# A graph network kernel: the first round's products turned edge by edge on ScalarE, and the first attention gathers moved into the degrees

### Which function is being tuned?

```python
def attention(x, qW, kW, vW, rows, cols):          # rows = src, cols = dst
    q = (x[rows] @ qW).reshape(e, 4, 24)
    k = (x[cols] @ kW).reshape(e, 4, 24)
    v = (x[cols] @ vW).reshape(e, 4, 24)
    exp_s = exp(clip(einsum('ehd,ehd->eh', q, k), -10.0, 10.0))
    norms = segment_sum(exp_s, rows)[rows]
    w = exp_s / (norms + 1e-08)
    return x + segment_sum(w[:, :, None] * v, rows).reshape(n, 96)

def convolution(x, src, dst, W_gcn, b_gcn, W_lin, b_lin):
    # self loops are added to src and dst
    h = x @ W_gcn
    deg = segment_sum(ones, dst); dinv = where(deg > 0, rsqrt(deg), 0)
    agg = segment_sum(h[src] * (dinv[src] * dinv[dst])[:, None], dst)
    return mish(agg + b_gcn + x @ W_lin + b_lin)

x = layernorm(x + attention(x, qW, kW, vW, src, dst))
x = layernorm(x + convolution(x, src, dst, W_gcn, b_gcn, W_lin, b_lin))
```

### Which lines change?

In the first round the column of an edge is known to within four (it was five), which makes the one-hots of the near column 64 wide instead of 80. For this, a drift is added to the rank with one more matmul. VectorE makes the products into `values`; ScalarE copies them with the last two dimensions turned, half a chunk at a time, into `by_edge`, in which the 192 values of one edge slice lie together; TensorE reads that. All 128 row one-hots are made whole, for the 392 slices at once, after the first two products; three PSUM banks take turns. In the second round each half has its own buffer of one-hots. The overflow edges are handled inside the degrees, GpSimd issues the gathers of the first six quads there, and SyncE loads the quads' own rows and slots there; attention's pipeline leaves these out.

```diff
-GROUPS, BLOCKS, GROUP_COLS, NEAR = 16, 29, 26, 5
+GROUPS, BLOCKS, GROUP_COLS, NEAR = 16, 29, 26, 4
 WINDOWS = ((0, 47), (21, 84), (48, 108), (76, 108))
+AHEAD = 6
...
-        return min(max(t // 16 - NEAR // 2, 0), CG - NEAR)
+        return min(max((t + 8) // 16 - NEAR // 2, 0), CG - NEAR)
...
-            hot_r = c1.enter_context(nc.sbuf_tensor("src_hot_r", [P, P, HALF], F16))
+            hot_r = c1.enter_context(nc.sbuf_tensor("src_hot_r", [P, P, ET], F16))
             hot_w = c1.enter_context(nc.sbuf_tensor("src_hot_w", [P, NW, HALF], F16))
-            moved = [c1.enter_context(nc.sbuf_tensor(f"src_moved{i}", [P, PARTS, NW, CH], F16)) for i in range(2)]
-            pM = [c1.enter_context(nc.psum_tensor(f"src_pM{i}", [P, 512], F32)) for i in range(2)]
+            values = [c1.enter_context(nc.sbuf_tensor(f"src_values{i}", [P, PARTS, NW, CH], F16)) for i in range(2)]
+            by_edge = [c1.enter_context(nc.sbuf_tensor(f"src_by_edge{i}", [P, CH // 2, PARTS * NW], F16)) for i in range(2)]
+            pM = [c1.enter_context(nc.psum_tensor(f"src_pM{i}", [P, 512], F32)) for i in range(3)]
...
                 def near_hot(h):
                     if h:
                         dve.wait_ge(s_val, PER * h)
                     for w in range(NW):
                         dve.tensor_scalar(hot_w[:, w, :], near16[:, h * HALF:(h + 1) * HALF], float(w), None, ALU.is_equal).then_inc(s_near, 1)
-
-                def values(k):
+                    dve.wait_ge(s_near, NW * (h + 1))
+
+                def product(k):
                     if k >= 2:
-                        dve.wait_ge(s_move, k - 1)
+                        dve.wait_ge(s_turn, 2 * (k - 1))
                     at = (k % PER) * CH
                     for part in range(PARTS):
-                        m = dve.tensor_tensor(moved[k % 2][:, part, :, :], hot_w[:, :, at:at + CH],
+                        m = dve.tensor_tensor(values[k % 2][:, part, :, :], hot_w[:, :, at:at + CH],
                                               val16[:, part, k * CH:(k + 1) * CH].unsqueeze(1).to_broadcast([P, NW, CH]), ALU.mult)
                     m.then_inc(s_val, 1)
 
                 def put(k):
                     c0, c1_ = span(k)
-                    dve.wait_ge(s_move, k + 1)
+                    dve.wait_ge(s_move, 2 * (k + 1))
                     if k:
                         dve.wait_ge(s_put, k)
                     dve.tensor_tensor(places[:, :, c0:c1_], places[:, :, c0:c1_],
-                                      pM[k % 2][:, 0:PARTS * G * (c1_ - c0)].rearrange("p (g c) -> p g c", c=c1_ - c0), ALU.add).then_inc(s_put, 1)
-
-                for h in range(2):
-                    if h:
-                        near_hot(h)
-                        rows_hot(h)
-                    else:
-                        rows_hot(h)
-                        near_hot(h)
-                    dve.wait_ge(s_near, NW * (h + 1))
-                    for k in range(PER * h, PER * (h + 1)):
-                        values(k)
-                        if k:
-                            put(k - 1)
+                                      pM[k % 3][:, 0:PARTS * G * (c1_ - c0)].rearrange("p (g c) -> p g c", c=c1_ - c0), ALU.add).then_inc(s_put, 1)
+
+                near_hot(0)
+                product(0)
+                product(1)
+                for r in range(P):
+                    dve.tensor_scalar(hot_r[:, r, :], row16[:, :], float(r), None, ALU.is_equal).then_inc(s_row, 1)
+                for k in range(2, CHUNKS):
+                    if k == PER:
+                        near_hot(1)
+                    product(k)
+                    put(k - 2)
+                put(CHUNKS - 2)
                 put(CHUNKS - 1)
                 dve.wait_ge(s_put, CHUNKS)
+
+            @block.scalar
+            def _(act):
+
+                for v in range(2 * CHUNKS):
+                    k, at = v // 2, v % 2 * (CH // 2)
+                    act.wait_ge(s_val, k + 1)
+                    if v >= 2:
+                        act.wait_ge(s_move, v - 1)
+                    act.activation(by_edge[v % 2][:, :, :].rearrange("p t x -> p x t"),
+                                   values[k % 2][:, :, :, at:at + CH // 2].rearrange("p a w t -> p (a w) t"), ACT.Copy).then_inc(s_turn, 1)
 
             @block.tensor
             def _(pe):
                 for k in range(CHUNKS):
-                    h = k // PER
                     c0, c1_ = span(k)
-                    to = pM[k % 2][:, 0:PARTS * G * (c1_ - c0)]
-                    if k >= 2:
-                        pe.wait_ge(s_put, k - 1)
+                    to = pM[k % 3][:, 0:PARTS * G * (c1_ - c0)]
+                    if k >= 3:
+                        pe.wait_ge(s_put, k - 2)
                     pe.matmul(to, e.zeros16[:, 0:P], e.zeros16[:, 0:PARTS * G * (c1_ - c0)], start=True, stop=False, skip_group_check=True)
-                    pe.wait_ge(s_row, P * (h + 1))
-                    pe.wait_ge(s_val, k + 1)
-                    for t in range(k * CH, (k + 1) * CH):
-                        o = column0(t) - c0
-                        m = pe.matmul(to.rearrange("p (g c) -> p g c", c=c1_ - c0)[:, :, o:o + NEAR], hot_r[:, :, t - h * HALF],
-                                      moved[k % 2][:, :, :, t - k * CH].rearrange("p a w -> p (a w)"), start=False, stop=t == (k + 1) * CH - 1,
-                                      skip_group_check=True)
-                    m.then_inc(s_move, 1)
+                    pe.wait_ge(s_row, P)
+                    for v in (2 * k, 2 * k + 1):
+                        pe.wait_ge(s_turn, v + 1)
+                        for t in range(v * CH // 2, (v + 1) * CH // 2):
+                            o = column0(t) - c0
+                            m = pe.matmul(to.rearrange("p (g c) -> p g c", c=c1_ - c0)[:, :, o:o + NEAR], hot_r[:, :, t],
+                                          by_edge[v % 2][:, t - v * CH // 2, :], start=False, stop=t == (k + 1) * CH - 1,
+                                          skip_group_check=True)
+                        m.then_inc(s_move, 1)
...
-                hot_r = c1.enter_context(nc.sbuf_tensor("src_hot_s", [P, P, HALF2], F16))
+                hot_r = [c1.enter_context(nc.sbuf_tensor(f"src_hot_s{i}", [P, P, HALF2], F16)) for i in range(2)]
...
-                            if h:
-                                dve.wait_ge(s_tab, 2)
                             for r in range(P):
-                                dve.tensor_scalar(hot_r[:, r, :], rank16[:, h * HALF2:(h + 1) * HALF2], float(r), None, ALU.is_equal)\
+                                dve.tensor_scalar(hot_r[h][:, r, :], rank16[:, h * HALF2:(h + 1) * HALF2], float(r), None, ALU.is_equal)\
...
+            pool.wait_ge(so_idx, 1)
+            pool.indirect_dma_start(ov_rows[:, 0, :], None, e.x[:, :],
+                                    bass.IndirectOffsetOnAxis(ap=ov_idx[:, 0:1], axis=0)).then_inc(so_rows, 16)
+            pool.indirect_dma_start(ov_rows[:, 1, :], None, e.x[:, :],
+                                    bass.IndirectOffsetOnAxis(ap=e.oth_i[:, NB:NB + 1], axis=0)).then_inc(so_rows, 16)
+
+            for s in range(AHEAD):
+                pool.memset(e.ahead.own[s][:, :, :], 0.0).then_inc(s_plain, 1)
+            for s in range(AHEAD):
+                pool.memset(e.ahead.x1r[s][:, :, D + 1:D + 3], 1.0).then_inc(s_plain, 1)
+                pool.memset(e.ahead.x1r[s][:, :, D + 3:R1], 0.0).then_inc(s_plain, 1)
+            for u in range(AHEAD):
+                for j in range(QUAD):
+                    b = u * QUAD + j
+                    pool.indirect_dma_start(e.ahead.dst_rows[u][:, j, :], None, e.x[:, :],
+                                            bass.IndirectOffsetOnAxis(ap=e.oth_i[:, b:b + 1], axis=0)).then_inc(e.ahead.d_rows[u], 16)
+            pool.wait_ge(so_rows, 32)
+            pool.wait_ge(s_plain, 3 * AHEAD)
...
+            pe.wait_ge(so_rows, 32)
+            for k in range(2):
+                m = pe.transpose(bank[0][0:D, k * P:(k + 1) * P], ov_rows[:, k, :], e.ident[:, :])
+            m.then_inc(so_T, 1)
+            pe.wait_ge(so_Tc, 1)
+            pe.matmul(bank[1][:, 0:D], ov_rowsT[:, 0, :], e.q_w[:, :], start=True, stop=True)
+            pe.matmul(bank[1][:, D:3 * D], ov_rowsT[:, 1, :], e.kv_w[:, :], start=True, stop=True).then_inc(so_qkv, 1)
+            pe.wait_ge(so_qkvc, 1)
+            pe.wait_ge(s_zero, 1)
+            for i in range(5):
+                pe.matmul(bank[i][:, 0:QN], zeros[:, 0:P], zeros[:, :], start=True, stop=False, skip_group_check=True)
...
+            sp.wait_ge(s_plain, AHEAD)
+            for u in range(AHEAD):
+                sp.dma_start(e.ahead.own[u][:, :, :], e.x[u * QN:(u + 1) * QN, :].rearrange("(p j) d -> p j d", j=QUAD))\
+                  .then_inc(e.ahead.d_own[u], 16)
+            sp.wait_ge(s_lo_out, 16)
+            for u in range(AHEAD):
+                sp.dma_start(e.ahead.lo_b[u][:, :, :].rearrange("p j n -> p (j n)"),
```

(165 more changed lines are left out.)

28 lines of the change are left out of this document (11 added, 17 removed).

### What did one profiled run look like?

How to read it: one execution, slowest core, us unless ns; L and a number is a source line. 1 busy time by engine, 2 the same in 40 slices (tenths; PEclk the granted TensorE clock), 3 DMA queues, 4 the chain that set the end, 5 groups by cost and what they waited for, 6 DMA issues and landing times. The chain is left out here.

```text
span 1734.5 us, 41401 instructions
## 1 busy us (share of the span) xinstructions
PE 1383.9 (80%) x10402; PEld 1150.7 (66%) x10402; DVE 1378.6 (79%) x5526; ACT 982.0 (57%) x2708; POOL 922.6 (53%) x962
## 2 busy tenths in 40 slices
PE   2389599356479999999999999388888888888883
PEld 2133136255368888888888888377777777777773
DVE  5844634854259999999999999589999999999996
ACT  0000000000237888888888887468787878787785
POOL 2000000000077777777777777277777777777771
PEclk9655556555789999999999999799999999999997
DMA  0000000000034544444544545345555555555552
GB/s 24 3 3 2 0 0 2 7 2 3 9 88 122 126 124 124 126 123 124 126 124 123 126 122 122 93 96 142 134 144 137 142 139 141 138 140 145 136 143 64
DMA packets 115108, 160.14 MB, mean 92 GB/s; under 512 B 25570, under 2 KB 99880, under 8 KB 114994
## 3 DMA queue, kind: packets, MB, share of 16 engines
q1 hardware_dynamic: 85068, 111.89, 22.1%
q0 software_dynamic: 29760, 46.72, 14.7%
q10 hardware_dynamic: 198, 0.60, 0.1%
HBM read 119.60 MB, written 39.92 MB: 92 GB/s over the span
## 5 line engine op out<-in xcount | busy, mean ns | idle before, releaser
L1096 POOL DMA_INDIRECT a_dst_rows<-in_x,src_oth_i x464 | 462.2, 996 | 150.1 <-issue 150.1
L1377 POOL DMA_INDIRECT c_rows<-x_rows,edge_src x464 | 449.2, 968 | 170.8 <-issue 170.8
L804 POOL MEMSET deg_zeros<- 128x432 f16 x1 | 0.5, 457 | 385.6 <-POOLq L440 385.6
L332 PE MATMUL src_pM<-src_moved,src_hot_r 128*128 128x240 f16 x392 | 165.0, 593 | 47.9 <-DVE src_moved L292 47.9
L1530 PE MATMUL c_bank<-ident,c_own_s 108*96 108x108 f32 x928 | 112.4, 265 | 102.4 <-DVE c_hot L1456 56.5
L1533 PE MATMUL c_bank<-c_hot,c_rows 128*96 128x128 f32 (+3 forms) x928 | 181.2, 338 | 0.0
L1147 ACT ACTIVATE a_x1r<-a_hid,a_shift,a_rstd 108x96 f32<-108x96 f32 x464 | 177.3, 455 | 0.1
L1530 PEld LDWEIGHTS c_bank<-ident,c_own_s 108*96 108x96 f32 x928 | 94.6, 165 | 123.5 <-issue 123.5
L1456 DVE TENSOR_SCALAR c_hot<-quad_rows,edge_rel,c_rows 128x188 f32<-128x188 f32 x464 | 150.8, 387 | 30.2 <-DMA c_rows<-x_rows,edge_src 21.7
L1269 PE MATMUL a_pKV<-kv_w,a_dstT 96*128 96x192 f32 x928 | 171.5, 328 | 0.0
L1545 PE MATMUL c_bank<-lin_w,c_ownT 100*108 100x96 f32 x928 | 163.8, 258 | 0.0
(11 more groups left out here) (297 smaller groups left out, 3256.3 us busy)
## 6 DMA issues: line engine op xcount, KB each, us to landing
x_rows<-a_x1r SPq DMA_DIRECT2D x115, 168.8 KB
c_own<-x_rows SPq DMA_DIRECT2D x115, 168.8 KB
c_dinvr<-dinv_rows SPq DMA_DIRECT2D x116, 162.0 KB
a_own<-in_x SPq DMA_DIRECT2D x115, 162.0 KB
out<-c_res SPq DMA_DIRECT2D x115, 162.0 KB
a_lo_b<-lo_rows SPq DMA_DIRECT2D x116, 108.0 KB
a_dst_rows<-in_x,src_oth_i POOLq DMA_INDIRECT x464
c_rows<-x_rows,edge_src POOLq DMA_INDIRECT x464
```

Source lines behind the costliest of these rows:

```text
L332: m = pe.matmul(to.rearrange("p (g c) -> p g c", c=c1_ - c0)[:, :, o:o + NEAR], hot_r[:, :, t - h * HALF], moved[k % 2][:, :, :, t - k * C ...
L1096: pool.indirect_dma_start(dst_rows[s][:, j, :], None, e.x[:, :], bass.IndirectOffsetOnAxis(ap=e.oth_i[:, b:b + 1], axis=0)).then_inc(d_row ...
L1377: pool.indirect_dma_start(rows[s][:, j, :], None, e.x1_rows[:, :], bass.IndirectOffsetOnAxis(ap=e.edge_src[:, b:b + 1], axis=0)).then_inc( ...
```

### How fast was the old version?

| measure | value |
| --- | --- |
| time, median of 3 | 1735.73 us |
| profiled execution, its own time | 1736.21 us |
| its span in the profile | 1734.5 us |
| busy: TensorE matmul, VectorE | 1383.9 us (80%), 1378.6 us (79%) |
| busy: ScalarE, GpSimd | 982.0 us (57%), 922.6 us (53%) |
| 90 to 160 us: TensorE busy, its granted clock | 67.56 of 70 us (166 matmuls), 0.50 |
| 210 to 285 us: TensorE busy, VectorE busy | 73.25, 24.05 of 75 us |
| 600 to 700 us (attention): TensorE, VectorE, ScalarE, GpSimd busy | 98.25, 93.39, 81.59, 76.53 of 100 us |
| VectorE waits for TensorE before it rebuilds the second round's one-hots | 24.3 us |
| GpSimd, idle before its first instruction of the degrees | 385.6 us |

### Faster or slower?

New time over old: 1.0442, so slower.

The changed kernel takes 1811.83 us (median of 4 runs, 1808.39 to 1813.61) where the kernel before took 1734.69 us in the same comparison: a ratio of 1.0442, 95% interval 1.042 to 1.0465. It is 77 us slower, and the range forecast was 1560 to 1640 us.

What follows compares the result with a forecast made beforehand. TensorE bounded the first round before; ScalarE's copies likely would after. 1735.7 - 113 - 19 - 28 = 1576 us, or about 1639 with slow copies; weighed between, 1588 us, 8 in 10 between 1560 and 1640.

Steps and rivals of the forecast that it cites:

- the rate of the copy: First round: ScalarE likely sets the pace, 28 turns of 2,688 elements at 2.2 us, 2.4 with waits, 68 us.
- slow case: First round: at a strided-output copy's 1.7 ns an element, 4.8 us a turn, 134 us; gain about 50, kernel about 1639.
- the dense rate: ScalarE's copy in the first round: about 0.75 ns an element past 0.2 us; held somewhat likelier; first-round gain 113 us.
- The strongest way to a slower kernel: First round: strided ScalarE turns over 10 us each, 280 us of pace for 165, ending near 1745 us; slower 0.02.
- TensorE's matmul on dense columns: First round: with a contiguous operand 192 wide, 0.16 to 0.19 us a matmul, 63 to 75 us in all.
- The start of the stage: First round, before the turns: about 36 us for narrow one-hots (8 us), six products and whole row one-hots (22 us).
- The second buffer in the second round: Second round: a second slot buffer removes the 19.5 us TensorE waited in mid-stage; counted as 19 us.
- The first round's sum but for the rate: First round: about 221 us becomes 36 + 68 + 4 = 108, gain 113 us; about 50 at the slower copy rate.
- moving the overflow edges and the first gathers into the degrees: Degrees to attention: of 32.6 us from the flag to attention's first matmul, about 28 us go.
- attention's steady pace: Attention: unchanged, since TensorE and VectorE are above nine tenths busy there; no gain counted.

### Why was the prediction wrong?

**Main cause.** The change puts 28 copies on ScalarE between VectorE's products and TensorE, and each took 12.1 us, since it writes 2,688 16-bit elements 384 bytes apart, at 4.5 ns each. 26 of them stand end to end for 314 us of the first round and set its pace. The new kernel takes 1811.8 us; with the two loops of this copy exchanged, so that it writes one dense run, it takes 1620.4 us, and with the copy left out, and TensorE reading the products strided as before, 1623.6 us. So the copy costs 188 us, and the rest of the change gains 110 us against the 1733.2 us that the kernel before took beside them.

**The step that failed: the rate of the copy.** The prediction took 2.2 us a turn from a dense 16-bit copy (512 elements in 597 ns), and as its slow case (4.8 us a turn, 1639 us for the kernel) the rate of a copy with a strided output (464 elements in 993 ns, 1.7 ns an element). That row was the right warning, but it writes 32-bit integers at a step of 16 bytes. Timed alone, 32-bit writes cost 1.8 ns an element at every step from 16 to 768 bytes, as that row said, and 16-bit writes cost 4.5 ns from a step of 16 bytes on. The slow rate was carried from 32-bit writes to 16-bit writes, 2.5 times too low, and the dense rate was held likelier with no strided row to bear it out. Even with the better order the turn takes 4.8 us, for the read is then strided at 1.7 ns an element, so the 2.2 us were not to be had in either order. That this is just the 4.8 us of the slow case is luck: there the rate came from a 32-bit write, here it is that of a 16-bit read.

The Trainium skill's page "ScalarE: Activation LUTs", section "Step-by-step: what each stage is for", states one element a cycle, measured as 0.833 ns an element. The dense copies agree with that (0.83 ns); the scattered ones do not. The Trainium skill's page "SBUF — State Buffer", section "Door 1: The DMA port swizzle", ties the loss from strides to 16-byte lines, and gives 8 bf16 elements as the step that is still free. The measurement differs for ScalarE's writes: 16-bit writes at steps of 2, 4 and 8 elements already took 1.1, 2.3 and 4.5 ns against 0.83, and the kernel's writes, 384 bytes apart, pay the 4.5 ns.

**Named, and priced too low.** The strongest way to a slower kernel was given as turns of over 10 us each, ending near 1745 us. That way was taken: 12.1 us each. It was left at a chance of 2 in 100. The 1745 us do not follow from the prediction's own terms either: a stage of 36 + 280 + 4 = 320 us in place of 221, less the 19 and 28 us gained elsewhere, gives 1788 us. The loss followed from the count and the rate, 28 x 12.1 = 338 us of ScalarE in place of 165 us of matmuls.

**What held.** TensorE's matmul on dense columns: the first 28 took 4.70 us, 0.17 us each, within the forecast of 0.16 to 0.19 (without the copy 28 of them, strided and as wide, took 9.54 us, 0.34 us each; TensorE's granted clock was 0.50, its lower level, around both). The start of the stage: 36 us forecast, 35.8 measured (65.0 to 100.8 us). The second buffer in the second round: 19 us forecast; the stage went from 138.7 to 117.9 us, and TensorE's wait between the halves (19.5 us before) is gone. The first round's sum but for the rate: with the loops exchanged and 4.8 us a turn it became 46.9 us shorter, where the slow case forecast about 50.

**The other term that was off: attention.** The prediction took off 28 us for moving the overflow edges and the first gathers into the degrees, and held attention's steady pace unchanged because TensorE and VectorE were over nine tenths busy. Between the start of the degrees and the first gather of the convolution the kernel gained 45.8 us: 693.7 us before (417.3 to 1111.0), 647.9 after (539.4 to 1187.3). Of these, 19.9 us came before attention's first matmul (70.3 us before, 50.4 after), fewer than the 28, as GpSimd leaves the degrees last, 6.6 us after the last instruction of VectorE there. The other 25.9 us came within attention, where the prediction had none. The 17.8 us above the forecast are nearly all of the difference between the slow case's 1639 us and the 1620.4 us with the loops exchanged. Busy is not the same as setting the pace. The windows of the kernel before, and of the kernel after, in the middle of attention (length; busy and count of PE, PEld, DVE, ACT, POOL; clock; DMA share; GB/s):

```profile
747.00:847.00 100.00, 97.86 (x737) 86.73 (x735) 93.11 (x365) 81.68 (x251) 76.54 (x78) 1.00 0.50 126
```

```profile
750.00:850.00 100.00, 100.00 (x765) 91.54 (x764) 95.87 (x386) 85.55 (x262) 76.11 (x79) 1.00 0.50 129
```

The gathers and the first matmuls on the rows that they fetch, before and after (duration in ns min/median/max, first and last start):

```profile
L1096 POOL DMA_INDIRECT a_dst_rows<-in_x,src_oth_i x464: 938/944/1664, 477.9 to 1080.3; - x155
L1249 PE MATMUL a_bank<-ident,a_dst_rows x464: 270/273/419, 487.6 to 1083.5; 128*96 128x128 f32 x155
```

```profile
L1262 PE MATMUL a_bank<-ident,a_dst_rows x464: 270/272/422, 589.8 to 1159.4; 128*96 128x128 f32 x155
L1114 POOL DMA_INDIRECT a_dst_rows<-in_x,src_oth_i x440: 940/944/1667, 591.7 to 1156.1; - x147
```

GpSimd issues 78 or 79 gathers in 100 us in both, one every 1.25 to 1.3 us, and within this loop its only idle time is the 0.3 us between one and the next. In the window before, TensorE does 737 matmuls and pauses; its waits there are for rows to land. In the one after, it does 765 and does not pause, for it works off the lead of 24 gathers, and at the end it stands 3 us behind the last gather in both kernels. So the gathers limited attention from end to end: 464 of them from 477.9 to 1080.3 us before, and the 440 that are left from 591.7 to 1156.1 us, which is 38.0 us less. 24 x 1.3 = 31 us of it are the gathers taken out; the rest is that the mean issue took 0.98 us in place of 1.00, and why is open. That the pace was GpSimd's is read from the traces; no run changed the gathers alone.

### What carries over to other kernels?

Before a copy is made to turn a layout, price it by a row with the same element size and the same side strided: on ScalarE a 16-bit element written 16 bytes or more apart cost 4.5 ns, a 32-bit one 1.8 ns, a strided 16-bit read 1.7 to 2.0 ns and a dense element 0.83 ns. Exchanging the loops so that the writes are dense and the reads strided was worth 191 us here at no other cost. And where one engine reads nine tenths busy, look at whether another one issues without a pause: here the traces read as if that one set the pace, and the work taken out of its loop came off the time. Look as well at where that work goes, for GpSimd's 24 gathers then ended the stage that they were moved to.

### What did the runs show that was not expected?

**The turn in its better order buys almost nothing over no turn.** With dense writes the kernel took 1620.4 us, with no copy at all 1623.6 us, and the runs of the two overlap (1619.8 to 1622.9, 1621.4 to 1627.2). In this stage ScalarE's 4.8 us a turn (28 of them, 135 us) stand against TensorE's 133.5 us for the strided matmuls, so the stage ends at 231.7 us and 234.1 us.

**TensorE's clock.** In the kernel without the copy, TensorE was busy for all of the window below, and its granted clock was 0.50, the lower of its two levels (1.2 GHz); in attention it was 1.00 at the same share. The columns are those of the windows above.

```profile
160.00:230.00 70.00, 70.00 (x214) 30.77 (x213) 22.89 (x28) 0.00 (x0) 0.00 (x0) 0.50 0.00 0
```

With dense columns and the copy's loops exchanged, TensorE was busy for 39.40 of the same 70 us, and the clock was 0.70, between the two levels:

```profile
160.00:230.00 70.00, 39.40 (x215) 32.17 (x216) 21.22 (x25) 68.06 (x15) 0.00 (x0) 0.70 0.00 0
```

So TensorE can read as fully busy, as in this strided stream, while its clock is low. Why the clock stayed down was not tried.

**A gather's issue stretched beside VectorE.** In the kernel after, of the 24 gathers issued during the degrees all but one took 0.94 to 1.17 us, and that one 11.36 us. From the timeline:

```profile
549.35 13.83 DVE L880 TENSOR_SCALAR deg_hot<-deg_hi 128x116 f16<-128x116 f16 x108
...
551.95 11.36 POOL L855 DMA_INDIRECT a_dst_rows<-in_x,src_oth_i  x1 [0.30 <-issue]
```

VectorE's 108 dense 16-bit one-hots end at 563.2 us and this issue at 563.3 us. In the kernels with the loops exchanged and without the copy, two issues were stretched, to 3.9 us and to 8.4 or 8.5 us, and the longer ended 0.8 us after VectorE's one-hots. It is not free: GpSimd's last gather ends the degrees (585.8 us, SyncE's last issue 582.6), and in all three kernels attention's first matmul follows 4.0 to 4.1 us after it. As an estimate from these two times, the long issue cost about 3 us, for without it SyncE would have been the last. That GpSimd is held off by VectorE's 16-bit work is what the coincidence suggests, and no run tested it.
